# Layer four of chain 0: LSTM biases by matmul, two gates in one activation, and a new order of the program

### Which function is being tuned?

```python
x = x + gated_graph(relu(layernorm(x)))      # one neighbour mix each way, sigmoid gates
x = x + three_part_graph(relu(layernorm(x))) # diagonal, upper, lower part of adj
x = x + windowed_lstm(relu(layernorm(x)))
x = x + graph_attention(relu(layernorm(x)))

def windowed_lstm(h):
    h = relu(adj @ (h @ Wg0 + bg0))
    h = relu(adj @ (h @ Wg1 + bg1))                 # [128 graphs, 128 nodes, 128]
    for p in range(1, 5):                           # "layer" p
        wins = h[:, :nw * p].reshape(B * nw, p, 128)   # nw = 128 // p
        for t in range(p):                          # LSTM from zero state
            g = wins[:, t] @ Wih[p-1].T + hs @ Whh[p-1].T + bih[p-1] + bhh[p-1]
            i, f, gg, o = split(g, 4)
            c = sigmoid(f) * c + sigmoid(i) * tanh(gg)
            hs = sigmoid(o) * tanh(c)
        h[:, p-1::p] = hs                           # last state of each window
    return h
```

### What was edited?

In layer four of chain 0, the biases no longer enter as an operand of the activation. They are put into the PSUM bank ahead of the input products, by one fp32r product of 512 columns per bank. Its stationary operand holds the four bias vectors as rows, split in a high and a low part, and its moving operand `half4` selects the gate of each half of the bank. The rows come from two transposes on TensorE (`b4T`). With the bias gone from the operand, one tanh of 2 x 128 columns covers i and g in each time step, and another covers f and o in steps one to three. The weights of gate g in layer four are doubled once on GpSimd, so that all four gates of all chains take the same scale of 0.25. Chains 1 to 3 keep one activation per gate with its bias. The gate tiles of layer four move into the tile `z`. All start times of PLAN, for every stage and engine, are new; only a few of them are shown.

```diff
+MERGED = (0,)
...
 STEPS = {
     "const": {
-        "pe": ["warm1", "warm0", "colsum"],
+        "pe": ["warm1", "warm0", "colsum", "b4T"],
         "act": ["fh0", "semH", "Wg0H", "W2H", "W1H"],
-        "dve": ["half", "warm", "identr", "fst", "fag", "fve", "ebH", "in0", "ebL", "colsum", "rsL", "in1", "a_in",
-                "out0", "out1", "a_out", "biasH", "biasL", "W3H", "bgH", "bgL", "gb", "gbO", "gbIF", "W4H", "w1",
+        "dve": ["half", "warm", "identr", "half4", "fst", "fag", "fve", "ebH", "in0", "ebL", "colsum", "rsL", "in1", "a_in",
+                "out0", "out1", "a_out", "biasH", "biasL", "W3H", "bgH", "bgL", "gb", "gbO", "gbIF", "b4c", "b4H",
+                "b4L", "W4H", "w1",
                 "w2", "maskr", "w2r", "w1r"],
-        "pool": ["ones", "zero", "ident", "frs", "fnb", "dg", "sem0", "sem1", "semL", "Wg0L", "W3L", "W1L", "W2L",
-                 "W4L"],
+        "pool": ["ones", "zero", "b4z", "ident", "frs", "fnb", "dg", "sem0", "sem1", "semL", "Wg0L", "W3L", "W1L", "W2L",
+                 "Wih4G", "Whh4G", "W4L"],
     },
...
         "last": {
-            "4.0xig": (107559, 102085, 111247, 112615), "4.0xfo": (108267, 102793, 111955, 113540),
-            "4.1rig": (119672, 106655, 114200, 116716), "4.1rfo": (123348, 107107, 114652, 117876),
-            "4.2xig": (123800, 108927, 116008, 120124), "4.2xfo": (126283, 109635, 117168, 120832),
-            "4.2rig": (127289, 110343, 118328, 121540), "4.2rfo": (128063, 110795, 118780, 121992),
-            "4.3rig": (130796, 115104, 122444, 124508), "4.3rfo": (131962, 115556, 122896, 124960),
+            "4.0xig": (107559, 102085, 111713, 113081), "4.0xfo": (108500, 102793, 112421, 113789),
+            "4.1rig": (123145, 106655, 114449, 116965), "4.1rfo": (123597, 107107, 114901, 117417),
+            "4.2xig": (125220, 109393, 116257, 119481), "4.2xfo": (126601, 110101, 117869, 120629),
+            "4.2rig": (127542, 110809, 118577, 121337), "4.2rfo": (128214, 111261, 119029, 121789),
+            "4.3rig": (131384, 115353, 122241, 124316), "4.3rfo": (131836, 115805, 122693, 124768),
...
-            "h": (134613, 119232, 125843, 129182), "hT01": (140050, 127069, 132414, 135053),
+            "h": (134655, 120189, 126161, 128886), "hT01": (139930, 127994, 132288, 135095),
...
+        b4c = sb("b4c", [2, 34])
+        b4_r, half4 = sb("b4_r", [2, P], F32R), sb("half4", [COLS], F32R)
...
+        n4 = GB * (P // MAX_SKIP)
+        ti4, tg4, tf4, to4 = ([t[:, at:at + n4] for t in z_flat] for at in (0, n4, 2 * COLS, 2 * COLS + n4))
+        ig4, fo4 = ([t[:, at:at + 2 * n4].rearrange("p (k n) -> p k n", k=2) for t in z_flat] for at in (0, 2 * COLS))
...
+        def by_gate(t, n):
+            return t[:, 0:4 * n].rearrange("p (k n) -> p k n", k=2)
...
+        b4_rows = bankB[0][0:34, 0:2 * P].rearrange("p (k d) -> p k d", k=2)
...
+        def over_half(t):
+            return t.rearrange("p (k o) -> p k o", o=1).to_broadcast([t.shape[0], 2, COLS // 2])
...
+                if step == "b4z":
+                    g.memset(b4c[:, :, :], 0.0).then_inc(done, 1)
...
+                if step in ("Wih4G", "Whh4G"):
+                    W = (WihT[:, 3, :] if step == "Wih4G" else WhhT[:, 2, :])[:, G * P:(G + 1) * P]
+                    pool.wait_ge(loaded["wih" if step == "Wih4G" else "whh"], 16)
+                    g.tensor_tensor(W, W, W, ALU.add).then_inc(done, 1)
...
+                    if p == MAX_SKIP:
+                        dve.wait_ge(*after_const("pool", "Wih4G"))
...
+                if step == "half4":
+                    dve.wait_ge(*after_const("pool", "ident"))
+                    v.tensor_tensor(half4[0:34, :].rearrange("p (k n) -> p k n", k=2), over_half(ident[0:34, 0:2]),
+                                    over_half(ident[0:34, 32:34]), ALU.add).then_inc(done, 1)
+                if step == "b4c":
+                    dve.wait_ge(*after_const("pool", "b4z"))
+                    dve.wait_ge(*after_const("dve", "gbO", "gbIF"))
+                    gates = gb[:, MAX_SKIP - 1, :].rearrange("p (r k) -> p k r", k=2)
+                    v.tensor_scalar(b4c[:, :, 0:2], gates, 4.0, None, ALU.mult)
+                    v.tensor_scalar(b4c[:, :, 32:34], gates, 4.0, None, ALU.mult).then_inc(done, 1)
+                if step == "b4H":
+                    dve.wait_ge(*after_const("pe", "b4T"))
+                    v.tensor_copy(b4_r[0:34, :, :], b4_rows).then_inc(done, 1)
+                if step == "b4L":
+                    dve.wait_ge(*after_const("dve", "b4H"))
+                    v.tensor_tensor(b4_r[32:34, :, :], b4_rows[32:34, :, :], b4_r[32:34, :, :], ALU.subtract
+                                    ).then_inc(done, 1)
...
-                    tiles = [t[c] for t in (ti, tg, tf, to, tc, c2, ig, fc, hs, H)]
+                    tiles = [t[c] for t in (ti4, tg4, tf4, to4, tc, c2, ig, fc, hs, H)]
                     lstm_cell("last", step, c, tiles, done)
...
-                which, dst = {"i": (I, ti), "g": (G, tg), "f": (F, tf), "o": (O, to)}[what]
+                both = c in MERGED and (what in ("i", "g") or s > 0)
+                if both and what in ("i", "f"):
+                    return
+                which, dst = {"i": (I, ti4), "g": (G, tg4), "f": (F, tf4), "o": (O, to4)}[what]
+                R = (bankA if which in (I, G) else bankB)[c]
                 at_0 = (COLS // 2 if which in (G, O) else 0) + s % 2 * n
-                src = (bankA if which in (I, G) else bankB)[c][:, at_0:at_0 + n]
                 act.wait_ge(*after("last", "pe", c, at + ("r" if s else "x") + ("ig" if which in (I, G) else "fo")))
-                gate(dst[c][:, 0:n], src, p, which).then_inc(done, 1)
+                if both:
+                    a((ig4 if which == G else fo4)[c], by_gate(R, n)[:, :, s % 2 * n:(s % 2 + 1) * n], ACT.Tanh, scale=0.25
+                      ).then_inc(done, 2)
+                elif c in MERGED:
+                    a(dst[c], R[:, at_0:at_0 + n], ACT.Tanh, scale=0.25).then_inc(done, 1)
+                else:
+                    a(dst[c], R[:, at_0:at_0 + n], ACT.Tanh, bias=gb[:, p - 1, which:which + 1], scale=0.25
+                      ).then_inc(done, 1)
...
+                if step == "b4T":
+                    pe.wait_ge(*after_const("dve", "b4c"))
+                    pe.wait_ge(*after("front", "act", 0, "z3"))
+                    for k in range(2):
+                        ins = nc.tensor.transpose(b4_rows[:, k, :], b4c[:, k, :], ident[:, :])
+                    ins.then_inc(done, 1)
...
+                    if c == 0:
+                        pe.wait_ge(*after_const("dve", "b4L"))
...
+                    if c in MERGED:
+                        k = int(what == "xfo")
+                        pe.wait_ge(*after_const("dve", "half4", "b4L"))
+                        mm_((bankA, bankB)[k][c][:, :], b4_r[0:34, k, :], half4[0:34, :], start=True, stop=False,
+                            skip_group_check=True)
...
-                        products(which, (x4H, WihH[:, p - 1, :], WihL[:, p - 1, :]), high_products, opens=gates[:1])
+                        products(which, (x4H, WihH[:, p - 1, :], WihL[:, p - 1, :]), high_products, opens=() if c in MERGED else gates[:1])
...
+                pe.wait_ge(*after_const("pool", "Whh4G"))
```

More of the change, by code:

```diff
@@ L107 @@
         "const": {
-            "warm1": (1556,), "warm0": (5872,), "colsum": (8528,),
+            "warm1": (1556,), "warm0": (5872,), "colsum": (8528,), "b4T": (36672,),
         },
         "front": {
[L111 to L116, removed]
+            "outb": (8754, 12007, 16003, 16469), "inb": (9220, 12473, 16935, 19569),
+            "hT": (9725, 12939, 17401, 20931), "in": (10247, 14243, 17841, 21371),
+            "gates": (11111, 15107, 20035, 25511), "out": (13379, 18705, 22235, 31764),
+            "z0": (23099, 29352, 35573, 44574), "z1": (23624, 29877, 36098, 46031),
+            "z2": (24461, 30714, 36935, 46556), "z3": (24986, 31239, 37460, 49793),
+            "sem": (26407, 32628, 38889, 51222),
         },
         "gcn": {
-            "q": (37985, 41834, 49414, 59498), "w0": (42738, 43670, 53263, 62005), "w1": (44602, 46031, 57196, 64335),
-            "w2": (54894, 47985, 60402, 67000),
+            "q": (37985, 42766, 48889, 60402), "w0": (41834, 45099, 54866, 62704), "w1": (43670, 47985, 57196, 65043),
+            "w2": (47081, 50318, 59498, 67000),
         },
         "lstm": {
[5 rows of a table removed]
[5 rows of a table added]
         },
         "pair": {
-            "3.0xig": (84131, 91418), "3.0xfo": (85941, 92348), "3.1xig": (87286, 96945), "3.1xfo": (88216, 97875),
-            "3.1rig": (89146, 98805), "3.1rfo": (90282, 99941), "3.2xig": (92813, 101155), "3.2xfo": (93743, 103453),
+            "3.0xig": (85011, 91418), "3.0xfo": (86821, 94208), "3.1xig": (87286, 96945), "3.1xfo": (88216, 97875),
+            "3.1rig": (89146, 98805), "3.1rfo": (90282, 99941), "3.2xig": (92348, 101155), "3.2xfo": (93278, 103453),
```

(35 more changed lines are left out.)

### What did one profiled run look like?

How to read it: one execution, slowest core, us unless ns; L and a number is a source line. 1 busy time by engine, 2 the same in 40 slices (tenths; PEclk the granted TensorE clock), 3 DMA queues, 4 the chain that set the end, 5 groups by cost and what they waited for, 6 DMA issues and landing times.

```text
span 155.2 us, 2893 instructions; the slowest of 8 cores (153.2 to 155.2 us)
## 1 busy us (share of the span) xinstructions
PE 145.5 (94%) x937; PEld 123.2 (79%) x937; DVE 125.2 (81%) x430; ACT 119.7 (77%) x321; POOL 29.5 (19%) x54
## 2 busy tenths in 40 slices
PE   5996999999999999999999999999999999889990
PEld 2464656969989998898999989878999998677770
DVE  3757999999965268797879898488898899999892
ACT  3273899889996529899996767565979889999970
POOL 2640643033457009000000000000000031413000
PEclk9999999999999999999999999999999999999999
DMA  3858920000000000000000000000000000000216
GB/s 97 221 110 215 282 84 0 0 2 0 6 0 0 0 4 2 0 0 0 0 4 0 0 2 0 4 0 0 2 0 4 0 0 0 4 0 2 68 39 170
DMA packets 7184, 5.13 MB, mean 33 GB/s; under 512 B 768, under 2 KB 6144, under 8 KB 7168
## 3 DMA queue, kind: packets, MB, share of 16 engines
q1 hardware_dynamic: 7168, 4.94, 11.9%
HBM read 3.89 MB, written 1.05 MB: 32 GB/s over the span
## 4 chain that ended last, share of the span: by engine, by line
PE 60%; DVE 15%; ACT 14%; DMA 4%; SPq 3%; issue 1%; DVEq 0%; ACTq 0%
PE bank L1097 14%; PE bank L1091 9%; PE bank L1083 8%; PE bank L1085 8%; ACT h L840 5%; DMA xin<-in_x 4%; PE bank L1050 3%; PE bank L1039 3%; DVE st L563 2%; PE bank L1077 2%; PE bank L1072 2%; PE bank L1058 2%; ACT u L874 2%; SPq L461 2%; PE bank L977 2%; ACT z L901 2%
## 5 line engine op out<-in xcount | busy, mean ns | idle before, releaser
L901 ACT ACTIVATE z<-bank,gb 128x128 f32<-128x128 f32 (+3 forms) x102 | 42.8, 463 | 11.3 <-PE bank L1097 5.7
L1097 PE MATMUL bank<-e,WhhT 128*128 128x128 f32 (+2 forms) x160 | 30.2, 331 | 0.5 <-DVE e L768 0.5
L492 POOL TENSOR_TENSOR rs<-ve,half 128x4 f32<-128x4 f32 (+1 forms) x17 | 17.2, 1014 | 50.6 <-DVE ve L574 50.6
L1097 PEld LDWEIGHTS bank<-e,WhhT 128*128 128x128 f32 x160 | 23.6, 190 | 3.7 <-DVE e L768 0.9
L1083 PE MATMUL bank<-hH,WihH 128*128 128x256 f32 (+2 forms) x72 | 21.8, 321 | 0.0
L1085 PE MATMUL bank<-hH,WihL 128*128 128x256 f32 (+2 forms) x72 | 20.5, 299 | 0.0
L840 ACT ACTIVATE h<-x,nb,rs 128x128 f32<-128x128 f32 x48 | 19.7, 487 | 0.2
L1091 PE MATMUL bank<-hL,WihH 128*128 128x256 f32 (+2 forms) x72 | 17.2, 302 | 0.0
L1083 PEld LDWEIGHTS bank<-hH,WihH 128*128 128x128 f32 x72 | 13.6, 189 | 0.6 <-ACT z L901 0.2
L1085 PEld LDWEIGHTS bank<-hH,WihL 128*128 128x128 f32 x72 | 13.6, 189 | 0.4
L1091 PEld LDWEIGHTS bank<-hL,WihH 128*128 128x128 f32 x72 | 11.6, 188 | 0.7 <-DVE hL L785 0.2
(11 more groups left out here) (141 smaller groups left out, 338.5 us busy)
## 6 DMA issues: line engine op xcount, KB each, us to landing
xin<-in_x SPq DMA_DIRECT2D x8, 128.0 KB, 3.8
WihT<-in_wih_t SPq DMA_DIRECT2D x1, 1024.0 KB, 13.7
out<-xin SPq DMA_DIRECT2D x8, 128.0 KB, 2.0
WhhT<-in_whh_t SPq DMA_DIRECT2D x1, 768.0 KB, 12.6
rows_bc<-in_rows SPq DMA_DIRECT2D x1, 320.0 KB, 9.4
mats<-in_sem_gcn_w SPq DMA_DIRECT2D x1, 320.0 KB, 10.1
graph_t<-in_graph SPq DMA_DIRECT2D x1, 256.0 KB, 3.8
attW<-in_att_w SPq DMA_DIRECT2D x1, 64.0 KB, 10.3
```

The costliest lines, as they stand in the source:

```text
L492: return g.tensor_tensor(rs[c][:, of], ve[c][:, 0, of], half[:, of], ALU.pow)
L901: return a(dst, src, ACT.Tanh, bias=gb[:, p - 1, which:which + 1], scale=(1.0 if which == G else 0.5) * (1.0 if p == 1 else 0.5))
L1097: ins = mm_(dst, weights[:, which * P:(which + 1) * P], x_, start=False, stop=True, skip_group_check=True)
```

### How fast was the old version?

| what | value |
|---|---|
| time, median of 3 runs | 156.4 us (156.28 to 156.71) |
| profiled execution's own time | 156.96 us |
| its span on the slowest core (core 6) | 155.2 us |
| spans of the eight cores | 153.2 to 155.2 us |
| TensorE (PE) busy | 145.5 us, 94% |
| VectorE (DVE) busy | 125.2 us, 81% |
| ScalarE (ACT) busy | 119.7 us, 77% |
| GpSimd (POOL) busy | 29.5 us, 19% |
| chain that ended last | PE 60%, DVE 15%, ACT 14% of the span |

### Faster or slower?

New time over old: 1.0116, so slower.

The changed kernel took 158.20 us (median of 4 runs, 157.99 to 159.10) where the kernel before took 156.56 us (156.28 to 156.83) beside it. The ratio is 1.0116, with a 95% interval from 1.0072 to 1.0160. The profiled execution took 158.28 us; its slowest core, core 5, has a span of 156.6 us and a granted clock of 0.995. So the time rose by 1.6 us where 0.2 us less was forecast.

The account below looks back on a forecast made before the run. TensorE was taken to bound the kernel until 124.64 us, then ScalarE with VectorE close. Adding 0.72 us on TensorE and saving 0.9 us gave -0.2 us, from 156.4 to 156.2 us, range 155.0 to 157.6 us.

Parts of the forecast that it names:

- What the products cost: Chain 0's layer four, saturated TensorE stretch: two bias products of 512 columns at 0.25 us each, paid in full.
- What the transposes cost: TensorE, saturated stretch: two added transposes at 0.11 us each, paid in full.
- the other preparations: Weight doubling on GpSimd and small VectorE operations: early or where those engines have slack, counted as nothing.
- What the merged activations bring: ScalarE-bound tail, chain 0's layer four: five merged pairs save 0.22 us each, about 1.1 us, counted as 0.9 us.
- What the new order does: New order of all engines: worth some tenths of a us either way, on top of the sum.
- The strongest rival of the forecast: TensorE's 0.72 us paid and VectorE replaces ScalarE in tail, or TensorE gaps before 120 us: 157.4 us; slower 0.34.

### Why was the prediction wrong?

Times "on cores 4 to 7" are the median span of these four cores, by which the kernel before has 154.0 us on the chip of most of these runs and 154.75 us on the chip of the others.

**Main cause.** The four bias products, and in them their 34 rows. Each stands between products of 128 rows, and TensorE loses time going in and coming out: 0.205 us from the start of the product ahead to its own, 0.431 us to the next and 0.228 us to the one behind, 0.86 us in all, where the same stretch without it takes 0.235 us. So it adds 0.63 us. Padded with zeros to 96 rows the three distances are 0.031, 0.317 and 0.118 us, 0.47 in all, and it adds 0.23 us. The difference of 0.40 us, four times, is 1.6 us of TensorE. The padded kernel took 154.2 us on cores 4 to 7, within 0.2 us of the kernel before, and with the products left out the kernel took 153.85 us; the change with 34 rows took 155.95 us in the old order on the same chip, and the change itself 155.9 us, 1.1 us over the kernel before, on the other chip.

**What the products cost.** This step failed. The prediction counted two products of 0.25 us, 0.50 us in all, paid in full. The number was wrong: the input step runs for time step zero and again for time step two, and each run opens both banks, so there are four. The price was wrong too: 0.25 us was read from a 512-column product of 128 rows, and the form of the new one, 34 rows, was not looked at. With 96 rows that price would have held (0.23 us). With 34 rows the four add 2.5 us to TensorE. Of this the time shows less, since TensorE waits a little where they are missing (at one such place it is idle 0.15 us): the change lies 1.1 to 1.6 us over the kernel before, and the kernel without the products 0.15 us under it.

**What stands behind the number of rows.** Products of 34 and of 64 rows have the long distances (0.431 and 0.421 us to the next start, in two kernels) and those of 96 rows do not (0.317 us). With 64 rows for two of the products and 96 for the other two, both kinds stood in one program. The Trainium skill, in "TensorEngine Tiling (Array Packing)", section "Key Properties", states that a change of tiling mode drains TensorE, and its part on when to use tiling puts contractions of 64 rows or fewer into row tiling. By that rule products of 34 and 64 rows would pay and those of 96 would not, and the trace agrees. That the engine was really in another tiling mode is not to be seen in any row here; the runs show only that the cost is there at 34 and 64 rows and gone at 96, and nothing between 64 and 96 was run.

**What the transposes cost.** 0.22 us was forecast, and their step takes 0.27 us. As at the bias products, the distances around them grow too: from the product ahead of them to the second one behind it is 0.75 us, where products of that kind stand 0.175 us apart, so they add about 0.4 us, an estimate. What of it reaches the time was not measured by itself. With the other preparations, which were counted as nothing, and the new order they cost 0.35 us: with neither bias products nor merged activations the kernel took 154.35 us on cores 4 to 7, the kernel before 154.0.

**What the merged activations bring.** The saving on ScalarE was right: a merged pair was put at 0.30 us and keeps the engine 0.26. What arrives at the end was put at 0.9 us and is 0.5 us (154.35 us unmerged, 153.85 us merged, neither with bias products). This term too was put too high. The chain of waits shows why: with separate activations it stays on ScalarE from 123.10 to 131.25 us, with merged ones it is on TensorE from 125.99 to 131.5 us, or on VectorE from 126.09 to 134.6 us where the padded products are in. The prediction named only VectorE for this and allowed 0.2 us.

**What the new order does.** The prediction allowed it some tenths. It lies in the 0.35 us above, and no run has it alone. It is not the cause of the loss, since the whole change in the old order is slow as well (155.95 us on cores 4 to 7, 1.95 us over the kernel before).

**The sum.** By cores 4 to 7 of one chip: 0.35 us for preparations and order, less 0.5 us for the merged activations, plus 0.35 us for four products of 96 rows (154.2 less 153.85), makes the 0.2 us of the padded kernel. What 34 rows add to that in time was not measured on this chip. On TensorE it is 1.6 us; on the other chip, with two products of 96 rows and two of 64, 0.7 to 0.9 us came back, in full the 0.8 us that the two save on TensorE. The sum would be 1.8 us by that; 1.6 us was measured at first and 1.1 us on the other chip. The strongest rival of the forecast, 157.4 us, paid only 0.72 us on TensorE and so stopped short of 158.2 us as well.

**What stays open.** The kernel before ran at 156.56 us beside the change at first and at 157.18 us when both were run again, and the ratio was then 1.0075 instead of 1.0116. No run tells why. How much of the 1.6 us of TensorE reaches the time is known no better than this: 0.9 us if the padded kernel and the change are each set against the kernel before on their own chip, up to 1.6 us by TensorE's starts.

### What carries over to other kernels?

Before a small matmul is put between large ones on a full TensorE, read the distances between starts around a product of its own number of rows, not its busy time: here padding the contraction from 34 to 96 rows with zeros took 1.6 us off TensorE, and the padded kernel is level with the kernel before within 0.2 us. Count the instructions of a new step by the loop that issues it, for each time that it runs. And when an engine is relieved, look at how full the next one is in the same stretch before crediting the saving to the end.

### What was not expected of the hardware?

- A bias product of 512 columns is shorter in the chain and on the engine with more rows: 0.431 us to the next start with 34 rows, 0.421 with 64, 0.317 with 96. The busy time hardly tells: 0.50 us with 34 rows and 0.48 with 96. The other costs lie in the starts around it, 0.17 us ahead of it and 0.11 us behind it.
- One activation of 256 columns without a bias operand keeps ScalarE 0.26 us to the next start, the same as one of 128 columns with a bias operand (0.25 us).
